# Fewer columns sorted early, more in the convolution, with a shifted transpose and the router's bias row on another engine

### What does this kernel compute?

```python
x = x + L0_gnn(layernorm(x), edge_index, edge_attr_64, ...)     # segment_sum over src, then an MLP
x = x + L0_ffn(layernorm(x), ...)                               # 8 experts
x = x + L1_gnn(layernorm(x), edge_weight, src, dst, ...)        # convolution, batch norm, tanh
x = x + L1_ffn(layernorm(x), ..., edge_index)                   # graph attention, 4 experts

def L0_ffn(x, Wr, br, ...):
    w = softmax(mean(x, axis=0) @ Wr + br)      # x comes in with a leading axis of 1: a gate of each token
    h = relu(bn(x @ W1[e] + b1[e])); h = relu(bn(h @ W2[e] + b2[e]))
    return sum over e of w[e] * (h @ Wo[e] + bo[e])

def L1_gnn(x, ...):
    support = x @ hamilton
    msgs = edge_weight[:, None] * support[edge_src]
    out = segment_sum(msgs, edge_dst, num_segments=N)
    return tanh(batch_norm(out))
```

### What does the change do?

- Of the third graph, 160 columns are sorted early (were 192) and 288 in the convolution (were 192), so that 576 columns are left for GpSimd to scatter (were 640).
- The first graph's columns are divided 4, 14, 5 (were 4, 13, 6), in units of 34: the last two parts have 544 and 224 chunks (were 512 and 256).
- In the convolution 6 columns are sorted a turn (were 4), with a ring of six buffers. TensorE takes three of them behind each set; before it took one behind every fourth chunk. VectorE makes the one-hots of a set before it adds the sums of the set before.
- In the dense part the first transposes of the next group come behind the products `("first", 2)`, and not ahead of them.
- The router's bias is added by VectorE; before it was a one-row product of TensorE for each tile.

```diff
@@ -109,11 +109,11 @@
     SETS = 4
-    PARTS = [c * 2 * g0.stage for c in (4, 13, 6)]
+    PARTS = [c * 2 * g0.stage for c in (4, 14, 5)]
     STARTS = [sum(PARTS[:q]) for q in range(len(PARTS) + 1)]
...
     CH0 = [sum(part_chunks[:q]) for q in range(len(PARTS) + 1)]
-    SORTED, SORTED_LATER = 6, 6
+    SORTED, SORTED_LATER = 5, 9
     assert STARTS[-1] == g0.cols
@@ -128,7 +128,7 @@
     KEPT = g2.cols - SORT
-    PER_TURN = 4
+    PER_TURN = 6
     SORT_TURNS = SORT_C // PER_TURN
@@ -206,7 +206,8 @@
         rX.restart(6 * TMAX)
-        SR = 4
+        SR, SR_C = 4, 6
+        assert PER_TURN % SR_C == 0
         where16 = rX.take(SR, CMAX, dt=F16)
@@ -229,7 +230,7 @@
         gb2r = rB.take(D)
-        brr = rB.take(NX, rows=1)
+        brr = rB.take(NX)
         wr = rB.take(KD, NX)
@@ -248,9 +249,8 @@
         iota16c = sort_scalars_c[:, 4 * SORT_C:SCALARS].bitcast(F16)
-        where16c = rS.take(SR, CMAX, dt=F16)
-        at16c, high16c, low16c = (rS.take(SR, P, dt=F16) for _ in range(3))
-        whole_c = rS.take(CMAX, dt=I32)
+        where16c = rS.take(SR_C, CMAX, dt=F16)
+        whole_c = where16c.rearrange("p a b -> p (a b)").bitcast(I32)[:, 2 * CMAX:3 * CMAX]
         table2 = rS.take(CMAX, R2)
@@ -283,6 +283,8 @@
         aring = rD.take(2, SS, A0)
+        rD.restart()
+        at16c, high16c, low16c = (rD.take(SR_C, P, dt=F16) for _ in range(3))
         rD.restart()
@@ -407,7 +409,7 @@
                    (gw1, by_k(gW1[0:D, :])), (gw1e, gW1[D:D + EA, :]), (gw2, by_k(t["L0_gnn_W2"])), (gb2r, row(t["L0_gnn_b2"]).broadcast_to([P, D])),
-                   (brr, row(t["L0_ffn_br"])), (wr, by_k(t["L0_ffn_Wr"])), (wg[:], by_k(t["L1_ffn_W_gat"]))]
+                   (brr, row(t["L0_ffn_br"]).broadcast_to([P, NX])), (wr, by_k(t["L0_ffn_Wr"])), (wg[:], by_k(t["L1_ffn_W_gat"]))]
         for q, name in enumerate(("att_src", "att_dst", "b_gat", "ln_gamma", "ln_beta")):
@@ -572,7 +574,7 @@
         BACK = ("first", "second", "third")
-        order = [("second", 0), ("first", 1), ("third", 0), ("second", 1), ("turn1", 0), ("first", 2), ("third", 1), ("mlp1", 0),
+        order = [("second", 0), ("first", 1), ("third", 0), ("second", 1), ("first", 2), ("turn1", 0), ("third", 1), ("mlp1", 0),
                  ("second", 2), ("first", 3), ("third", 2), ("mlp2", 0), ("second", 3), ("first", 4), ("third", 3), ("second", 4),
@@ -1289,9 +1291,11 @@
                         lg = bank[3][:, 0:TG * NX].rearrange("p (t e) -> p t e", e=NX)
-                        d.add(v.tensor_reduce(gmx[:], lg, AX, ALU.max))
+                        d.add(v.tensor_tensor(gate_next[:], lg, brr.unsqueeze(1).broadcast_to([P, TG, NX]), ALU.add))
                         own()
-                        v.tensor_tensor(gate_next[:], lg, gmx[:].unsqueeze(2).broadcast_to([P, TG, NX]), ALU.subtract).then_inc(s_sh, 1)
+                        d.add(v.tensor_reduce(gmx[:], gate_next[:], AX, ALU.max))
+                        own()
+                        v.tensor_tensor(gate_next[:], gate_next[:], gmx[:].unsqueeze(2).broadcast_to([P, TG, NX]), ALU.subtract).then_inc(s_sh, 1)
                         v.wait_ge(s_ex, past(f, 1, 1))
@@ -1318,7 +1322,7 @@
                 if part == "both":
-                    d.enter(f[0], 3 * NORM + 1 + 2 + TG + 3 + 1 + NX * TG)
+                    d.enter(f[0], 3 * NORM + 1 + 2 + TG + 4 + 1 + NX * TG)
                 if part == "back":
@@ -1333,37 +1337,47 @@
 
-            def convolution(i, sorting):
-
-                for s in range(2):
-                    v.wait_ge(s_m1[s], past(i, 16, 16))
-                    v.wait_ge(s_mm1[s], past(i, SC, FREE))
-                    record = mring[:, s, :].bitcast(F32)
-                    for c in range(SC):
-                        v.tensor_scalar(oh[:, s * SC + c, :], iota[:], record[:, c * R1 + 1:c * R1 + 2], record[:, c * R1 + 2:c * R1 + 3], ALU.is_equal, ALU.mult).then_inc(s_oh1[s], 1)
-                for s in range(2):
-                    if sorting:
-                        for j in range(s * (PER_TURN // 2), (s + 1) * (PER_TURN // 2)):
-                            u = past(i, PER_TURN, j)
-                            place_onehots(at16c, where16c, iota16c, pos_c, chunk_c, j % SR, bass.ds(u, 1), u + (SORT_A + SR + 1))
-                    _, at = nc.values_load_multi_w_load_instructions(off1[:, bass.ds(past(i, 2 * SC, s * SC), SC)], engines=DVE_ONLY, min_val=0, max_val=(TILES - 1) * P, skip_runtime_bounds_check_because=CLAMPED)
-                    for c in range(SC):
-                        p_ = s * (SC // 2) + c // 2
-                        if c % 2 == 0:
-                            v.wait_ge(s_mm1[s], past(i, SC, c + 2 + FREE))
-                        own()
-                        a = big[:, :, bass.ds(at[c], P)]
-                        sums_ = bank[4 + p_ % 4][:, (c % 2) * KD * P:(c % 2 + 1) * KD * P].rearrange("p (k n) -> p k n", k=KD)
-                        d.add(v.tensor_tensor(a, a, sums_, ALU.add))
-                        if c % 2:
-                            signal(s_pair)
-
-            with v.Fori(0, SORT_TURNS) as i:
-                d.enter(i, 2 * SC)
-                convolution((i, 0), True)
-            d.leave(SORT_TURNS)
-
-            v.wait_ge(s_smm, SORT + 2 * SR)
+            def make_onehots1(i, s, sorting):
+
+                v.wait_ge(s_m1[s], past(i, 16, 16))
+                v.wait_ge(s_mm1[s], past(i, SC, FREE))
+                record = mring[:, s, :].bitcast(F32)
+                for c in range(SC):
+                    v.tensor_scalar(oh[:, s * SC + c, :], iota[:], record[:, c * R1 + 1:c * R1 + 2], record[:, c * R1 + 2:c * R1 + 3], ALU.is_equal, ALU.mult).then_inc(s_oh1[s], 1)
+                if sorting:
+                    for j in range(s * (PER_TURN // 2), (s + 1) * (PER_TURN // 2)):
+                        u = past(i, PER_TURN, j)
+                        place_onehots(at16c, where16c, iota16c, pos_c, chunk_c, j % SR_C, bass.ds(u, 1), u + (SORT_A + SR + 1))
+
+            def add_sums1(i, s):
+
+                _, at = nc.values_load_multi_w_load_instructions(off1[:, bass.ds(past(i, 2 * SC, s * SC), SC)], engines=DVE_ONLY, min_val=0, max_val=(TILES - 1) * P, skip_runtime_bounds_check_because=CLAMPED)
+                for c in range(SC):
+                    if c % 2 == 0:
+                        v.wait_ge(s_mm1[s], past(i, SC, c + 2 + FREE))
+                    own()
+                    a = big[:, :, bass.ds(at[c], P)]
+                    sums_ = bank[4 + c // 2][:, (c % 2) * KD * P:(c % 2 + 1) * KD * P].rearrange("p (k n) -> p k n", k=KD)
+                    d.add(v.tensor_tensor(a, a, sums_, ALU.add))
+                    if c % 2:
+                        signal(s_pair)
+
+            def convolution(i, last, sorting):
+
+                d.enter(i[0], 2 * SC)
+                make_onehots1(i, 0, sorting)
+                add_sums1(last, 1)
+                make_onehots1(i, 1, sorting)
+                add_sums1(i, 0)
+
+            make_onehots1((None, 0), 0, True)
+            make_onehots1((None, 0), 1, True)
+            add_sums1((None, 0), 0)
+            with v.Fori(0, SORT_TURNS - 1) as i:
+                convolution((i, 1), (i, 0), True)
+            d.leave(SORT_TURNS - 1)
+
+            v.wait_ge(s_smm, SORT + SR + SR_C)
             v.wait_ge(s_tab, 16)
@@ -1379,9 +1393,10 @@
             with v.Fori(0, C1 - SORT_TURNS) as i:
-                d.enter(i, 2 * SC)
-                convolution((i, SORT_TURNS), False)
+                convolution((i, SORT_TURNS), (i, SORT_TURNS - 1), False)
             d.leave(C1 - SORT_TURNS)
+            add_sums1((None, C1 - 1), 1)
+            own()
 
@@ -1773,7 +1788,7 @@
                 for j in range(PER_TURN):
-                    place_values(high16c, low16c, at16c, high_c, low_c, j % SR, bass.ds(i * PER_TURN + j, 1), i * (2 * PER_TURN) + (2 * SORT_A + 2 * j + 1))
+                    place_values(high16c, low16c, at16c, high_c, low_c, j % SR_C, bass.ds(i * PER_TURN + j, 1), i * (2 * PER_TURN) + (2 * SORT_A + 2 * j + 1))
             a.wait_ge(s_merged, 1)
@@ -2008,8 +2023,7 @@
                             for k in range(KD):
-                                pe.matmul(bank[3][:, j * NX:(j + 1) * NX], xT[:, k, cols(j)], wr[:, k, :], start=(k == 0), stop=False)
-                            mm = pe.matmul(bank[3][:, j * NX:(j + 1) * NX], ones[0:1, :], brr, start=False, stop=True)
+                                mm = pe.matmul(bank[3][:, j * NX:(j + 1) * NX], xT[:, k, cols(j)], wr[:, k, :], start=(k == 0), stop=(k == KD - 1))
                         mm.then_inc(s_lg, 1)
@@ -2032,7 +2046,7 @@
             pe.wait_ge(s_szero, 2)
-            clear_sorted(high16c, where16c).then_inc(s_smm, SR)
+            clear_sorted(high16c, where16c).then_inc(s_smm, SR_C)
 
@@ -2047,9 +2061,9 @@
                         mm.then_inc(s_mm1[s], 1)
-                        if sorting and (c + 1) % (2 * SC // PER_TURN) == 0:
```

(5 more changed lines are left out.)

### Where does the old version spend its time?

The page is one execution under the profiler, slowest core; times in us unless marked ns, Lnnn a source line. Parts: engine busy times, 40 slices in busy tenths (PEclk is TensorE's granted clock), DMA queues, the critical chain, the costliest instruction groups (busy, mean ns, idle before and its releaser), DMA issues.

```text
span 5522.5 us, 87430 instructions
## 1 busy us (share of the span) xinstructions
PE 3939.2 (71%) x21816; PEld 2638.9 (48%) x21817; DVE 3221.0 (58%) x8881; ACT 1707.5 (31%) x2980; POOL 3993.5 (72%) x4121
## 2 busy tenths in 40 slices
PE   0000096559999999999867667665778988888884
PEld 0000044545555555555555555554555555565553
DVE  7789878973443444434466666665654444444446
ACT  4886471002222222222211111110333434434332
POOL 1777777777777777777777777776777777777771
PEclk9999996559999999999978888886779898999896
DMA  8222435730000000000033333335011111111116
GB/s 293 52 54 53 114 59 120 178 108 7 7 11 7 7 7 6 8 8 6 10 116 102 102 103 103 102 101 126 2 18 32 28 30 30 28 32 29 31 30 248
DMA packets 498274, 346.31 MB, mean 63 GB/s; under 512 B 369871, under 2 KB 417500, under 8 KB 495740
## 3 DMA queue, kind: packets, MB, share of 16 engines
q0 software_dynamic: 144768, 148.57, 12.8%
q1 hardware_dynamic: 303416, 114.45, 8.2%
q10 hardware_dynamic: 49988, 82.30, 4.7%
HBM read 234.63 MB, written 109.57 MB: 62 GB/s over the span
## 4 chain that ended last, share of the span: by engine, by line
POOL 50%; issue 22%; DMA 11%; PE 8%; DVE 5%; SPq 3%; ACT 1%; POOLq 0%; DVEq 0%; ACTq 0%
POOL rec L832 34%; POOL rD L868 10%; POOL rH L856 7%; PE psum L2048 4%; DMA rH<-xl,mring 3%; DMA rD<-rA 3%; DMA rD<-gat,mring 2%; PE psum L2122 2%; DMA rec<-rD,iring 2%; SPq L648 1%; PE psum L1901 1%; DMA mring<-rec 1%; PE psum L2158 0%; DVE rD L887 0%; DVE rD L889 0%
## 5 line engine op out<-in xcount | busy, mean ns | idle before, releaser
L832 POOL DMA_INDIRECT rec<-pring,iring x1422 | 1397.3, 983 | 439.1 <-issue 439.1
L868 POOL DMA_INDIRECT rD<-gat,mring x1072 | 1018.5, 950 | 348.3 <-issue 336.4
L832 POOL DMA_INDIRECT rec<-rD,iring x782 | 775.2, 991 | 343.7 <-issue 237.2
L856 POOL DMA_INDIRECT rH<-xl,mring x832 | 799.8, 961 | 290.3 <-issue 248.7
L2048 PE MATMUL psum<-rO,rH 128*128 128x128 f32 x3328 | 543.9, 332 | 338.5 <-DMA rH<-xl,mring 274.8
L2048 PEld LDWEIGHTS psum<-rO,rH 128*128 128x128 f32 x3328 | 504.4, 240 | 382.9 <-issue 253.0
L1744 ACT ACTIVATE rH<-psum,bnf 128x512 f32<-128x512 f32 x416 | 323.4, 777 | 810.0 <-PE psum L1965 810.0
L1357 DVE TENSOR_TENSOR rB<-rB,psum 128x256 f32 x832 | 350.0, 421 | 355.0 <-PE psum L2048 238.6
L1255 DVE SCALAR_TENSOR_TENSOR rX<-psum,gate,rX 128x256 f32 (+1 forms) x416 | 181.1, 479 | 602.2 <-issue 522.4
L2122 PE MATMUL psum<-rB,rS 128*128 x832 | 475.6, 712 | 4.3 <-issue 4.3
L2130 PE MATMUL psum<-rS,rH 128*128 128x256 f32 x1664 | 414.9, 406 | 3.0 <-DVE ham L1492 3.0
(11 more groups left out here) (317 smaller groups left out, 7127.8 us busy)
## 6 DMA issues: line engine op xcount, KB each, us to landing
rec<-rB SPq DMA_DIRECT2D x60, 528.0 KB, 14.7
rS<-rec ACTq DMA_DIRECT2D x120, 264.0 KB, 2.8
rD<-in_edge_attr SPq DMA_DIRECT2D x45, 544.0 KB
rec<-pring,iring POOLq DMA_INDIRECT x1422
rD<-gat,mring POOLq DMA_INDIRECT x1072
rB<-experts_out SPq DMA_DIRECT2D x7, 2048.0 KB, 11.5
rH<-xl,mring POOLq DMA_INDIRECT x832
experts_out<-ham ACTq DMA_DIRECT2D x52, 256.0 KB
```

What stands on the lines that cost most here:

```text
L832: pool.indirect_dma_start(into, bass.IndirectOffsetOnAxis(ap=iring[:, s, c:c + 1], axis=0), record, None).then_inc(s_sc[s], 16)
L856: pool.indirect_dma_start(rows1[:, s * SC + c, :], None, xl_d[:], bass.IndirectOffsetOnAxis(ap=mring[:, s, c * R1:c * R1 + 1], axis=0)).th ...
L868: pool.indirect_dma_start(r2[:, s, c * GW:(c + 1) * GW], None, gat_d[:], bass.IndirectOffsetOnAxis(ap=mring[:, s, c * R2:c * R2 + 1], axis ...
```

### How fast was the old version?

| | before |
|---|---|
| Median of 3 runs | 5526.48 us |
| The profiled execution's own time | 5524.31 us |
| Its span | 5522.5 us |
| Mean granted clock of TensorE | 0.87 |
| Busy: TensorE, VectorE, ScalarE, GpSimd | 3939.2 us (71%), 3221.0 us (58%), 1707.5 us (31%), 3993.5 us (72%) |
| Dense part, 1242 to 2690 us: TensorE busy | 1376.93 of 1448 us, granted clock 0.95 |
| Convolution, 2800 to 3820 us: TensorE, VectorE, GpSimd busy | 700.05, 652.79, 753.83 of 1020 us, granted clock 0.81 |
| Chain that ended last | GpSimd 50%, issue 22%, DMA 11%, TensorE 8%, VectorE 5% |

### Faster or slower?

Change in run time: -1.2%.

The changed kernel takes 5463.59 us, the median of 4 runs (5458.82 to 5465.97), against 5527.07 us before: a ratio of 0.9881, with a 95% interval of 0.9869 to 0.9894. That is 63.5 us less, where 80 us were forecast (5446 us, range 5424 to 5474). The time lies inside the range.

What follows compares the result with a forecast made beforehand. The prediction took GpSimd to bound the kernel where the change acts. The convolution starting about 78 us earlier and about 2 us gained in it gave 5526 - 78 - 2 = 5446 us, range 5424 to 5474.

Steps and rivals of the forecast that it cites:

- the two sides: Ahead of the convolution: GpSimd's scatters 83 us shorter, the dense part some 75 us earlier, again nearly level; convolution about 78 us earlier.
- the dense part's sum: Ahead of the convolution: 41 us transposes, up to 20 us bias, 10 us sums, a few more early sort; some 75 us.
- The scatters: GpSimd ahead of the convolution: 64 columns fewer at 1.29 us a scatter take off 83 us.
- The shifted transposes: Dense part: an expert step of about 3.4 us fills TensorE's idle 4.7 us, about 41 us over twelve groups.
- The bias product: Dense part's router: four times 0.38 us saved in each of thirteen groups, up to 20 us.
- The start of the dense part: First graph's last part: 32 chunks fewer at 0.31 us each, 10 us; the shorter early sort a few more.
- The convolution: GpSimd's pace is 1.26 us a gather; its other 42 us idle are waits, partly recoverable; about 2 us gained.
- its sum for TensorE: Convolution: 10.5 us of products plus six sort columns, 20.1 us a turn against 20.2 us of GpSimd.
- The feared case: Convolution: full TensorE falls behind, 48 turns each 2 us longer, ending at about 5544 us; slower given 0.04.
- the column of the sort: Convolution: TensorE's cost for one column of the sort, priced at 1.61 us, six columns a turn.

### Why was the prediction right on the whole, and what was wrong inside?

**What set the outcome.** The kernel got 63.5 us faster because the convolution's first gather starts 60.9 us earlier (2762.28 to 2701.39 us in the traces). Two things have to end for it to start: GpSimd's scatters, which now end 83 us earlier, and the dense part, whose last output products come 57.3 us earlier, since it starts 17.0 us earlier and is 40.3 us shorter. The dense part ends last now, and GpSimd waits 26.91 us for it. The prediction had the two sides right and held them to be level afterwards, 75 and 83 us earlier, with 78 us for the gather; the smaller side counts, and it came out at 57 us. Both sides had to move. With the 64 columns scattered again and the dense part left as changed, the kernel took 0.9986 of the time before. With the transposes and the bias product put back and the columns left as changed, it took 0.9957. With both sides changed it took 0.9881. That the total fell inside the range owes something to luck: one term of the dense part's sum, 41 us, gave next to nothing, and another was worth about twice its price.

**The scatters (forecast 83 us) were right.** 64 scatters at 1.29 us each gave 82.8 us in the trace. The forecast that the dense part would cut this short was right as well; it cut it by more than was forecast.

**The shifted transposes (forecast 41 us) were the step that failed.** It held that one expert step of 3.4 us would fill TensorE's wait of 4.68 us ahead of the first transposes, so that the wait would go. The wait was filled, but it came back behind the transposes: TensorE waited 5.4 us a group before (53.9 us in ten) and 5.2 us after (56.9 us in eleven). Putting the transposes back in the changed kernel moved the ratio from 0.9881 to 0.9891, within the intervals, and the dense part by 2.8 us. In one group the steps in question take 19.04 us before and 19.05 us after. What holds them is VectorE's queue: normalisation, attributes, the adds of expert 0's output. The expert step that was moved had been covering the second half of that queue. I read the wait ahead of the transposes as idle time to be filled, and did not ask what the work that was to fill it had been hiding where it stood. That the queue is what holds them is read from the releasers in the two traces; no kernel was run with VectorE's work in another order.

**The bias product (forecast up to 20 us) was mis-sized: some 35 to 50 us.** Putting it back into the changed kernel cost 49 us by the ratios (0.9881 to 0.9970) and 51.6 us of the dense part; with the transposes in their old place it was 36 us by the ratios (0.9891 to 0.9957) and 43.8 us of the dense part (1481.0 to 1524.8 us). The prediction counted its own instructions, four times 0.38 us a group. The trace shows 3.33 us saved in most groups, and half of it is not in these instructions: the eight expert products behind the router's step took 5.40 us at a granted clock of 0.71 and 0.67, and 3.68 us at 1.00 after the change. The slow ones came in eleven of twelve groups before, in six of twelve with both the bias product and the old order put back, and in none of twelve after the change. Over twelve groups the stretch around the router's step got shorter by 39.8 us, and the whole dense part by 40.3 us, so this is where the dense part's gain lies. The two errors partly cancelled: 41 + 20 = 61 us were forecast for the two dense steps, and 42 us measured by putting both back.

**The start of the dense part (forecast 10 us from the shorter last part of the first graph's sums, and a few more from the shorter early sort) came out near in size:** 17.0 us. The split was wrong. The kernel with 192 columns sorted early and the new division starts its dense part at 1235.60 us, against 1225.62 us before and 1208.58 us after the change. So the new division alone cost 10 us, and with it in place the early sort's 32 columns gave 27 us. The shorter last part counts only since VectorE now waits 9.24 us for its records; that it gives 10 us there is an estimate and was not run.

**The convolution (forecast about 2 us) came out near, at 4 us, but its sum for TensorE was wrong.** From the first gather to the first scatter behind it the kernel took 1085.4 us before and 1081.2 us after. The windows view of this stretch, before and after (length, TensorE busy, its weight loads, VectorE, ScalarE, GpSimd, then granted clock, DMA share, GB/s):

```profile
2762.28:3847.72 1085.44, 732.70 (x4440) 590.61 (x4441) 690.68 (x2045) 123.67 (x384) 799.79 (x833) 0.80 0.39 106
```

```profile
2701.39:3782.57 1081.18, 774.27 (x5016) 616.20 (x5017) 747.64 (x2237) 184.49 (x576) 806.22 (x832) 0.85 0.38 106
```

The feared case, in which TensorE fills up and costs 2 us a turn, was far off: TensorE is busy 774.27 / 52 = 14.9 us a turn of 20.8, not 20.1. The term that was mis-sized is the column of the sort, priced at 1.61 us. That added the busy times of its wide and its narrow products, and the two overlap: in TensorE's timeline the six products of a column mostly take 1.07 us together before, and those of three columns 2.90 us after, 0.97 us each. With 4 columns a turn and the new order of VectorE and TensorE the stretch took 1082.1 us at a granted clock of 0.81, with 6 columns 1081.2 us at 0.85, so two columns more a turn cost nothing that can be seen. What the new order itself is worth was not run alone: the five kernels that have it took 1080.2 to 1082.3 us in this stretch, 3 to 5 us less than the one trace of the kernel before.

### What carries over to other kernels?

Where two chains end within some microseconds of each other, a cut in one alone is worth little; count both, and take the smaller. Before moving work into an engine's wait, ask what that work covers where it stands: if the same queue of another engine stands behind both places, the wait moves along with it. The busy times of groups of TensorE's products, which overlap, don't add up to its load; take the engine's busy time in the stretch.

### What did the runs show of the hardware that was not expected?

A few narrow products in dense work cost more than their own time. Behind 3.3 us of 8-column and one-row products, during which TensorE counts as busy without a gap, the granted clock was 0.71 and then 0.67 over the next 5.5 us, and eight products of 512 columns took 5.40 us in place of 3.60. With the one-row products gone, 1.7 us of 8-column products were left, the clock stayed at 1.00, and the eight took 3.68 us. The drop doesn't follow each time: with the one-row products the eight took 3.70 us in one of twelve groups of the kernel before, in two with the bias product alone put back, and in six with the old order put back too. Without the one-row products it came in none of twelve. What decides it from group to group is open.

The clock was also low around several short waits: in the changed kernel TensorE waited 1.44, 1.55 and 1.94 us within 7 us, with only transposes between. The granted clock was 0.50, the lower level, from 2518 to 2524 us, and the sixteen output products behind took 5.12 us, against 3.62 us in an unbroken stretch.
